# First attention: normalisation behind the maxima of slot two, feed-forward transposes and query stack later in slot three

## What was changed

On VectorE the normalisation of the previous row, two instructions, moves from before the maxima of slot two to behind them. On TensorE the transposes of the feed-forward rows move from ahead of slot three's scores to behind slot three's product with the values, and the first half of the query stack moves behind the turned values. On ScalarE the copy of the feed-forward rows moves behind the exponentials of slot three, and the copy of the queries behind that of the turned values. No work is added or removed.

```diff
@@ pe_step
                     pe_maxT(pe, n, 0)
                 if ahead:
                     pe_keys(pe, a)
+                scores(3)
+                if cur:
+                    pe_av(pe, c, 2)
                 if feeds:
                     if old:
                         pe.wait_ge(s_knorm, o + 1)
                     elif fed:
                         pe.wait_ge(s_xup, BATCH + p + 1)
                     pe_ffn_rows(pe, q)
-                scores(3)
-                if cur:
-                    pe_av(pe, c, 2)
                 if ahead:
+                    pe_turned_values(pe, a)
                     if feeds:
                         pe.wait_ge(s_fT, q + 1)
                     elif old:
...
                     pe.wait_ge(s_qlo, a + 1)
                     pe_stack(pe, a, 0)
-                    pe_turned_values(pe, a)
@@ act_step
                 if ahead:
                     copy_keys(act, a)
-                if 0 <= c - 3 < BATCH:
-                    copy_ffn_rows(act, c - 3)
                 if c == BATCH - 2:
                     act_affinities(act, 0)
                 exps(3)
+                if 0 <= c - 3 < BATCH:
+                    copy_ffn_rows(act, c - 3)
                 if ahead:
-                    copy_queries(act, a, 0)
                     act.wait_ge(s_vt_ps, a + 1)
                     wait(act, s_vc_ps, a)
                     nc.scalar.copy(vT[:], PS[:, VALUES, 0:GROUPS * KEEP].rearrange("p (v k) -> p v k", v=GROUPS))\
                         .then_inc(s_vt, 1)
+                    copy_queries(act, a, 0)
@@ dve_step
                     dve_query_low(dve, a)
-                if old:
-                    norm(dve, o)
                 if c == BATCH - 2:
                     for step in (dve_logits, dve_best, dve_strike):
                         step(dve, 0)
                 reduces(2)
+                if old:
+                    norm(dve, o)
```

## The computation

```python
x = x + 0.5 * ffn0(layernorm(x))          # x @ W.T + b + (x @ V_r) @ C.T
x = x + attention0(layernorm(x))          # 16 heads of 8, only the KEEP = 102 best-routed keys of each head
x = x + 0.5 * ffn0(layernorm(x))
x = x + 0.5 * experts(layernorm(x))
x = x + attention1(layernorm(x))
x = x + 0.5 * experts(layernorm(x))

# attention0, per batch row b and head h
s = q @ k.T / sqrt(8); s = where(keep, s, -1e30)
o = softmax(s) @ v
```

## Where the time went without the edit

| what | value |
|---|---|
| time, median of 3 | 1112.88 us |
| profiled execution, time | 1112.32 us |
| its span | 1110.5 us |
| TensorE busy | 1005.3 us (91%) |
| VectorE busy | 879.3 us (79%) |
| ScalarE busy | 746.2 us (67%) |
| GpSimd busy | 598.0 us (54%) |
| one row of the first attention, from slot zero at 183.53 to 194.26 in the chain that ended last | 10.73 us |
| exponentials of the first attention (L1103), x64 | mean 1025 ns |
| maxima of the first attention (L1223), x64 | mean 1010 ns |

### Profiler output for the unedited kernel

One profiled execution on the slowest core, in us unless ns is written; L12 is line 12 of the kernel. 1 busy time (PEld: TensorE's weight loads), 2 busy tenths in 40 slices (PEclk: granted clock), 3 DMA queues, 4 the chain that ended last, 5 costly groups with the idle time before them and its releaser, 6 DMA issues.

```text
span 1110.5 us, 23908 instructions
## 1 busy us (share of the span) xinstructions
PE 1005.3 (91%) x8787; PEld 503.8 (45%) x8787; DVE 879.3 (79%) x1959; ACT 746.2 (67%) x1235; POOL 598.0 (54%) x754
## 2 busy tenths in 40 slices
PE   6938899998999999999988898988789999999997
PEld 4515455554444444444434444444434444444443
DVE  7767789885887788778878888988847887787875
ACT  3756777775556665666658888888756666666664
POOL 5851376865767766676550211232117566676664
PEclk9958999996999999999989999999969999999999
DMA  8000000003477336743600000000074467544770
GB/s 256 8 1 2 2 3 3 2 2 72 86 152 151 88 85 142 154 100 82 127 1 2 2 2 1 3 2 2 1 154 88 91 141 164 125 102 104 161 163 21
DMA packets 46403, 79.08 MB, mean 71 GB/s; under 512 B 4712, under 2 KB 11696, under 8 KB 45904
## 3 DMA queue, kind: packets, MB, share of 16 engines
q1 hardware_dynamic: 46288, 77.55, 31.6%
HBM read 74.40 MB, written 3.15 MB: 70 GB/s over the span
## 4 chain that ended last, share of the span: by engine, by line
PE 46%; DVE 18%; ACT 12%; POOL 8%; issue 8%; DVEq 0%; POOLq 0%; ACTq 0%
PE PS L2057 6%; PE PS L2058 6%; PE PS L2059 6%; ACT probs L1753 5%; POOL stacks L2232 4%; POOL xn L379 3%; PE PS L1548 3%; DVE probs L2179 3%; PE PS L2077 3%; DVE mz L1844 3%; PE PS L2079 3%; PE PS L2078 3%; DVE hid L2184 3%; PE PS L1517 2%; ACT PS L2145 2%
## 5 line engine op out<-in xcount | busy, mean ns | idle before, releaser
L2232 POOL TENSOR_TENSOR stacks<-hid,hid_hi 128x512 f16<-128x512 f32 x256 | 295.5, 1159 | 205.4 <-ACT hid_hi L2135 205.3
L2145 ACT ACTIVATE PS<-PS,m_bg 128x512 f32<-128x512 f32 x256 | 169.0, 660 | 161.1 <-PE PS L2059 160.7
L2179 DVE TENSOR_TENSOR probs<-PS,w_wide 128x512 f32<-128x512 f32 x256 | 175.8, 687 | 91.4 <-ACT PS L2145 90.6
L2184 DVE SCALAR_TENSOR_TENSOR hid<-PS,m_bu,probs 128x512 f32<-128x512 f32 x256 | 192.3, 751 | 9.0
L2135 ACT CAST hid_hi<-hid 128x512 f16<-128x512 f32 (+1 forms) x272 | 166.0, 610 | 32.8 <-DVE hid L2184 32.1
L1844 DVE TENSOR_REDUCE mz<-PS 128x2 f16<-128x512 f32 x256 | 165.1, 691 | 24.7 <-PE PS L1525 22.2
L1753 ACT ACTIVATE probs<-PS 128x1024 f32<-128x1024 f32 x128 | 131.7, 1029 | 32.9 <-PE PS L1517 32.7
L346 POOL TENSOR_TENSOR var_eps<-moments,epsilon 128x2 f32<-128x2 f32 (+1 forms) x88 | 17.5, 199 | 182.5 <-DVE moments L1873 169.2
L2057 PE MATMUL PS<-x_hi,wg_hi 128*128 128x512 f16 x272 | 103.9, 382 | 3.6 <-DVE probs L2179 3.6
L2058 PE MATMUL PS<-x_lo,wg_hi 128*128 128x512 f16 x272 | 103.8, 381 | 0.0
L2077 PE MATMUL PS<-hid_hi,wd_hi 128*128 128x512 f16 x256 | 97.2, 380 | 7.1 <-POOL stacks L2232 7.0
(11 more groups left out here) (238 smaller groups left out, 1961.0 us busy)
## 6 DMA issues: line engine op xcount, KB each, us to landing
w_wide<-w_scratch SPq DMA_DIRECT2D x128, 512.0 KB, 11.4
out_dram<-X SPq DMA_DIRECT2D x8, 256.0 KB, 16.8
w_wide<-wg_dram SPq DMA_DIRECT2D x1, 1088.0 KB, 7.6
w_wide<-wu_dram SPq DMA_DIRECT2D x1, 1088.0 KB, 9.9
w_wide<-wd_dram SPq DMA_DIRECT2D x1, 1088.0 KB, 10.0
w_scratch<-wT SPq DMA_DIRECT2D x16, 64.0 KB, 1.6
X<-x_dram SPq DMA_DIRECT2D x1, 768.0 KB, 5.2
sel<-sel_dram SPq DMA_DIRECT2D x1, 512.0 KB, 3.8
```

The source lines that it names most:

```text
L2145: nc.scalar.activation(gate_shared if k == 0 else gate, gate, ACT.Silu, bias=m_bg[0:m, e:e + 1], scale=1.0 / WS).then_inc(s_silu, 1)
L2179: nc.vector.tensor_tensor(gw[:, r, :], PS[:, (cp + k) % 2, :], w_wide[:, cp, k - 1, :], ALU.mult).then_inc(s_gw, 1)
L2184: nc.vector.scalar_tensor_tensor(hid[:, r, :], PS[:, 2 + (cp + k) % 2, :], m_bu[:, e:e + 1], gw[:, r, :], ALU.add, ALU.mult).then_inc(s_hi ...
L2232: nc.gpsimd.tensor_tensor(hid_lo(r), hid[:, r, :], hid_hi[:, r, :], ALU.subtract).then_inc(s_hlo, 1)
```

## On the chip

Change in run time: +0.78%.

The changed kernel takes 1122.82 us, median of 4 runs (1121.77 to 1123.92), against 1112.88 us (1112.13 to 1113.79): a ratio of 1.0078, 95% interval 1.0059 to 1.0096. It is 9.94 us slower. The sign was forecast; the size lies above the predicted range.

What follows compares the result with a forecast made beforehand. It took TensorE as close to the bound, with slot three's scores and the next row's slot zero as gates. A loss of 0.3 to 0.6 us over eleven rows, 3.3 to 6.6 us, gave 1117.6 us, range 1111.5 to 1120.5.

Steps and rivals of the forecast that it cites:

- The sign: Whole kernel: slower, given a chance of 0.70; faster 0.17, within 0.2% 0.13.
- the predicted range: Whole kernel: 1111.5 to 1120.5 us, around a predicted 1117.6 us.
- the sum: First attention's rows: a loss of 0.3 to 0.6 us in each of eleven rows with all parts, 3.3 to 6.6 us.
- forecast to come 0.55 us earlier: First gate, steady row: with normalisation and 0.44 us of transposes out of the way, maxima and slot three's scores start earlier.
- the 0.44 us of feed-forward transposes and 0.47 us of turned values: Second gate, steady row: work now ahead of the query stack, which begins 0.55 us earlier and 0.91 later, net 0.36 later.
- an extra of up to 0.2 us: Steady row: the stack also waits for the feed-forward copy, now behind a 1.03 us exponential on ScalarE; may add this much.
- nothing later in a row gives the loss back: Steady row, after slot zero: nothing seen that recovers slot zero's delay of 0.3 to 0.4 us.
- The prediction's way to the other side: Rows: the copy lands earlier, VectorE's shorter chain carries through, each row gains about 0.3 us, 1109.5 us; faster had chance 0.17.

Runs made afterwards that it cites:

- the first four experiments: Changed kernel with old order in fill 1118.91 us, eight filler matmuls 1118.94, stack first everywhere 1118.09; kernel before with new order in fill 1118.49; against 1114.95 us.

## Afterwards

### Why the prediction had the sign right and the size wrong

**The main cause of the size is what the new order does while the pipeline fills, above all to TensorE's clock.** The first attention works on 16 batch rows as a pipeline. In the two steps that fill it ahead of row 0, the query stack used to run on TensorE while ScalarE copied the keys. With the turned values ahead of it, TensorE waits 0.71 us for that copy, and its granted clock, which had come back from half (1.2 GHz) to full (2.4 GHz) at 91.5 us, came back at 109.2 us. The fill, up to slot zero of row 1, took 32.03 instead of 25.20 us in the traces. With the old order put back in these two steps alone the changed kernel took 1118.91 us, 4.0 us over the kernel before on the same chip, where the changed kernel stood 8.4 us over it on its second chip. With the new order in these two steps alone the kernel before became 3.5 us slower. That the clock carries most of it was shown by adding work: with eight matmuls that nothing reads in the filling steps of the changed kernel, the clock was at full from 92.6 us (and once more at half, for 3.4 us), the fill took 28.16 us, and the time was 1118.94 us, 4.0 us over the kernel before on that chip. By the times the filling steps are worth 3.5 us put in, and 4.4 us taken out (8.4 less 4.0, on two chips), about as much as the rows behind them; in the pair of traces they are the larger part, 6.83 us.

**The step that failed is the sum, "at 0.3 to 0.6 us over the eleven rows that have all the parts".** It came to 3.3 to 6.6 us, against 9.94 us measured. It priced the swap of stack and turned values where the pipeline is full, and put it at nothing in the filling steps, where the same swap acts with little else for TensorE to do; there the traces have 6.83 us. The profile of before had a hint: a clock of 0.50 up to 91.5 us and 1.00 after it, in the middle of the filling steps that the change reorders.

The Trainium skill, "TensorE: Matmul & The Clock Gate", Part 1, says that the throttled state is the default and that "activity releases the throttle". The traces agree in that the clock rose while TensorE was at work: before, after 3.75 us without a gap. But the gap of 0.71 us is not shown to be what delayed it. With the old order put back in every step TensorE worked for 7.8 us without a gap, from 89.35 us, before the clock rose at 97.15 us; with the old order put back in the filling steps alone, where TensorE runs the same instructions up to there, it rose at 87.8 us. With the new order there it came back for the rest of the fill at 109.2 to 109.7 us, in all four traces without the eight matmuls. The same part of the Trainium skill calls the moment of the change run-variable, as the hardware's phase is not the kernel's. Here the changed kernel with the old order in the fill spread from 1115.81 to 1123.81 us over ten runs of the same program.

**The steady rows came out at the predicted size, but by another wait than the one that was summed, so that their size was in part luck.** In each row TensorE writes scores in four slots; VectorE takes maxima of them, and ScalarE exponentials. The maxima of slot two and slot three's scores were forecast to come 0.55 us earlier. From the scores of slot two to those of slot three it takes 1.81 us instead of 2.35 us, 0.54 us less. The row was forecast to lose 0.3 to 0.6 us, and loses 0.41 us (11.14 against 10.73 us). But the sum put the loss down to the 0.44 us of feed-forward transposes and 0.47 us of turned values that TensorE now does ahead of the query stack. With the stack put back ahead of the turned values in every step the row still took 11.14 us: the stack must wait for ScalarE's copy of the feed-forward rows, which reads the bank that the stack writes, and that copy now stands behind the exponentials of slot three. TensorE waited 0.52 us for it there. In the changed kernel the stack follows 0.43 us behind the start of that copy, in that experiment as well. The prediction had this wait as an extra of up to 0.2 us; it is the gate itself.

**That nothing later in a row gives the loss back held for the full rows.** Ten of the eleven lose 3.4 us together, and the other one 0.1 us. Two earlier rows, which are normalised but have no feed-forward rows, gain 0.35 us each (10.30 against 10.65 us), which the prediction left out, and the last two rows lose 1.1 us. These add up to 3.9 us, inside the forecast 3.3 to 6.6 us, and near the 4.0 us that the changed kernel with the old order in the fill lay over the kernel before.

**The prediction's way to the other side,** a faster kernel, was a copy that lands early enough for each row to gain 0.3 us. It exists only where the copy is absent: in the rows without feed-forward rows.

What stays open: what in the new order keeps the clock at half, the gaps or what TensorE does between them; and how much of the chip-to-chip and run-to-run spread is the clock. Ten of the 31 runs of the kernel before on the chip of the first four experiments took 1116.02 to 1117.81 us, with a mean clock of 0.956 to 0.960, and the other 21 at most 1115.27 us, with 0.960 to 0.964; no trace shows where those ten lost it. One run of the changed kernel had a mean clock of 0.965 over its span and still took 1121.16 us, and no trace of that run exists. Nor does any run have the new order at a clock that stays full, so the 1.5 us of the order itself is worked out and not measured alone.

### What to carry to other kernels

Price an order of instructions twice: in the full pipeline, and in the steps that fill it, where a piece that hid a wait may be all that kept TensorE at work. When two kernels differ by a few us after a stretch in which TensorE idled, compare the granted clock by stretches before any wait: here its rise came 17.7 us later in the new order. Take more than one trace for it, as the rise came at 87.8 us in one kernel and at 97.15 us in another that ran the same instructions up to there. When a piece moves behind another on one engine, follow who reads the bank that it shares: the copy that empties the bank is the gate, not the pieces that stand in between.

### What was not expected of the hardware

In the changed kernel TensorE was busy for 7.07 of the 7.50 us from 91.5 to 99 us and the granted clock stayed at half for another 10 us, while before it rose after 6.45 busy us of 7.50. With the old order put back in every step it was busy for 7.79 of 7.80 us at half clock before the rise. So the busy share of a stretch does not tell by itself when the clock comes back. And a clock that 56 extra matmuls had brought to full ahead of the attention fell again in both orders, at 88.3 and 89.1 us, and left the time of the kernel before where it was, 1113.83 against 1113.90 us.
